# A fused cross-attention and MLP kernel: the MLP's rows turned one step earlier, its weights split from four whole blocks, its sums begun while a product runs

## The edit

A step j is one of the four of a tile.

- `hidden_round` of the next tile stands in step 0 (before: 1), `hidden_rest` in step 1 (before: 2), `norm` and `hidden_sums` of the tile after the next in step 3 (before: of the next tile, in step 0). `mid` is loaded two tiles ahead, in two DMAs; on the DMA queue a tile's transposes stand ahead of that load and behind the store of the tile before and the load of the residual, as before.
- `mid` and the raw weights lie as four blocks in one row, so that the high part of three blocks is one ScalarE operation and their low part one VectorE operation (before: two each). The scale of the weights is an operand of these, and `scale1` and `scale2` are gone; `postnorm_w` is no longer multiplied into `w1` but into the rows, in `norm`.
- The sums `peaks` and `levels`, which find the scales, are at the end of stage A, where the first quarter of `w1` is loaded too. The other quarters are loaded in the order of use; `w2`'s quarter j is split in step j, not in the step before.
- `up` signals after its blocks 1, 3 and 5, and the sums of `gather` wait for these one after the other.
- The first high part of a block no longer waits for a scaled copy, and neither do GpSimd's sums, which are of raw blocks.

```diff
+def weight_blocks(w, s, m_axis):
+
+
...
+    if m_axis:
+        return [rows[:, :, s * HALF + i * C:s * HALF + (i + 1) * C] for i in range(2)]
+    return [rows[:, 4 * s:4 * s + 4, i * C:(i + 1) * C] for i in range(2)]
...
+def load_blocks(sp, raw, halves, loaded):
+
+
+    r = raw.rearrange("p (b c m) -> p b c m", b=4, c=2)
+    sp.dma_start(r[:, 1:3].rearrange("p b c m -> p (b c) m"), halves[0]).then_inc(loaded, 16)
+    for b, part in ((0, halves[1][:, 0:2]), (3, halves[1][:, 2:4])):
+        sp.dma_start(r[:, b], part).then_inc(loaded, 16)
 
...
                 elif name == "dL":
-                    if not isinstance(b, int) or b < B - 1:
+                    if b < B - 1:
                         load_next(b + 1)
+                    else:
+                        sp.wait_ge(filled, at(B - 1, USES, "lT0"))
+                        sp.wait_ge(drained, at(B - 1, DRAINED, "zA1"))
+                        load_blocks(sp, inputs[:, :], weight_blocks(w1, 0, True), w1_first)
                 elif name == "dB":
...
+
+            def peaks():
+
+                dve.wait_ge(mlp_consts, 32)
+                dve.wait_ge(part_read, B)
+                dve.tensor_reduce(peak_w[:, 0:1], wmax[:, 0:B // 2], AX.X, ALU.max)
+                dve.tensor_reduce(peak_w[:, 1:2], wmax[:, B // 2:B], AX.X, ALU.max)
...
+                dve.tensor_copy(wide[:, :, :], peak_w[:, :].rearrange("p (c o) -> p c o", o=1).to_broadcast([P, 3, P])
+                                ).then_inc(level_step, 1)
...
+            def levels():
+
...
+                dve.tensor_scalar(pw_row[:, :], pw_row[:, :], inv[:, 3:4], 2.0 ** 8, ALU.mult, ALU.mult)
+                dve.tensor_scalar(up_inv[:, :], up_inv[:, :], 2.0 ** -20, None, ALU.mult)
...
+
+        raw1 = inputs[:, :], spare(w1_c), w1_odd[:, :], inputs[:, :]
+        raw2 = spare(w2_c), w2_odd[:, :], spare(w2_c), w2_odd[:, :]
+
+        def block_of(raw, s, i):
+
+            return raw[s][:, i * HALF:(i + 1) * HALF]
 
         def tokens(a, t):
...
             def load_mid(t):
                 after(sp, h_lo, t)
-                sp.dma_start(mid[:], tokens(mid_dram, t)).then_inc(mid_loaded, 16)
+                rows = tokens(mid_dram, t)
+                sp.dma_start(mid[:, 1:3].rearrange("p b n -> p (b n)"), rows[:, 0]).then_inc(mid_loaded, 16)
+                sp.dma_start(mid[:, 0:4:3], rows[:, 1].rearrange("p (b n) -> p b n", b=2)).then_inc(mid_loaded, 16)
 
             def transposes(t):
                 sp.wait_ge(h_lo, t + 1)
-                after(sp, up_filled, STEPS * (t - 1))
+                after(sp, up_filled, 3 * STEPS * (t - 1))
                 for v in range(2):
...
             load_mid(0)
-            for dst, src in ((pw[:], post_w), (b1c[:], b1), (b2_row[:], b2.partition_broadcast(P))):
-                sp.dma_start(dst, src).then_inc(consts_loaded, 16)
-            weights(0)
-            weights(1)
+            load_blocks(sp, raw1[1], weight_blocks(w1, 1, True), w1_loaded[1])
+            load_blocks(sp, raw2[0], weight_blocks(w2, 0, False), w2_loaded[0])
+            load_blocks(sp, raw1[2], weight_blocks(w1, 2, True), w1_loaded[2])
             transposes(0)
-            weights(2)
-            weights(3)
+            sp.wait_ge(w1_lo, 1)
+            load_blocks(sp, raw1[3], weight_blocks(w1, 3, True), w1_loaded[3])
+            load_blocks(sp, raw2[1], weight_blocks(w2, 1, False), w2_loaded[1])
+            load_mid(1)
+            sp.wait_ge(w2_lo, 1)
+            load_blocks(sp, raw2[2], weight_blocks(w2, 2, False), w2_loaded[2])
+            sp.wait_ge(w2_lo, 2)
+            load_blocks(sp, raw2[3], weight_blocks(w2, 3, False), w2_loaded[3])
+            sp.wait_ge(w1_lo, 3)
...
                     if pos == 6:
                         mm.then_inc(up_first, 1)
-                mm.then_inc(up_filled, 1)
+                    elif pos in (1, 3, 5):
+                        mm.then_inc(up_filled, 1)
 
...
-            pe.wait_ge(level_step, 3)
-            for i in range(3):
-                mm = pe.transpose(up_ps[:, 0:2, :].rearrange("p a n -> p (a n)")[:, i * P:(i + 1) * P], wide[:, i, :], idn[:])
...
                 act.wait_ge(normed, t * 2 + 2)
                 after(act, turned, t * 32)
-                act.activation(h16[:, 0, 0:2], mid[:, 0, :], ACT.Copy)
-                act.activation(h16[:, 0, 2], mid[:, 1, C:2 * C], ACT.Copy).then_inc(h_hi, 1)
+                act.activation(h16[:, 0, 0:3], mid[:, 1:4], ACT.Copy).then_inc(h_hi, 1)
...
                 act.activation(g16[:, j % 2, 0, 3:7], g_sum[:], ACT.Identity, scale=g_scale[:, 0:1]).then_inc(g_hi, 1)
 
-            def scale1(s):
-                act.wait_ge(raw_loaded[s % 2], 16 * (s // 2 + 1))
-                r = raw(w1_c, w1_odd, s)
-                for c in range(HC):
-                    part = r[:, c * HALF:(c + 1) * HALF]
-                    ins = act.activation(part, part, ACT.Identity, scale=pws[:, c:c + 1])
-                ins.then_inc(w1_scaled, 1)
-
-            def scale2(s):
-                act.wait_ge(raw_loaded[2 + s % 2], 16 * (s // 2 + 1))
-                r = raw(w2_c, w2_odd, s)
-                act.activation(r, r, ACT.Identity, scale=w2_scale[:, 0:1]).then_inc(w2_scaled, 1)
-
-            def high(s, w_c, blocks, scaled, lo, hi):
-
-                act.wait_ge(scaled, s + 1)
+            def high(s, w_c, raw, scale, loaded, lo, hi, used):
+
+
+                act.wait_ge(loaded[s], 48)
                 if s == STEPS - 1:
-                    act.wait_ge(lo, s)
-                act.activation(w_c[:, s, 0, 0:2].rearrange("p o (c m) -> p o c m", c=2), blocks(s)[4], ACT.Copy)
-                act.activation(two(w_c[:, s, 0, 2]), blocks(s)[3], ACT.Copy).then_inc(hi, 1)
-
-            def high_sums(s, w_c, w_sum, added, hi):
+                    act.wait_ge(lo, used)
...
+            def high_sums(s, w_c, w_sum, scale, added, hi):
                 act.wait_ge(added, 4 * s + 4)
-                act.activation(w_c[:, s, 0, 3:7], w_sum[:], ACT.Copy).then_inc(hi, 1)
+                act.activation(w_c[:, s, 0, 3:7], w_sum[:], ACT.Identity, scale=scale[:, 0:1]).then_inc(hi, 1)
+
+            def weights1(s):
+                high(s, w1_c, raw1, w1_scale, w1_loaded, w1_lo, w1_hi, 2)
+                high_sums(s, w1_c, w1_sum, w1_scale, w1_added, w1_hi)
+
+            def weights2(s):
+                high(s, w2_c, raw2, w2_scale, w2_loaded, w2_lo, w2_hi, 3)
+                high_sums(s, w2_c, w2_sum, w2_scale, w2_added, w2_hi)
 
...
             def tile(t, first=False, more=True):
                 for j in range(STEPS):
                     if first and j + 1 < STEPS:
-                        scale1(j + 1)
-                        high(j + 1, w1_c, blocks1, w1_scaled, w1_lo, w1_hi)
-                        scale2(j + 1)
-                        high_sums(j + 1, w1_c, w1_sum, w1_added, w1_hi)
+                        weights1(j + 1)
                     first_of_up(t, j)
+                    if first:
+                        weights2(j)
                     gelu(t, j)
                     if j == 1 and not first:
                         first_of_down(t - 1)
                     gelu_round(t, j)
-                    if first and j + 1 < STEPS:
-                        high(j + 1, w2_c, blocks2, w2_scaled, w2_lo, w2_hi)
-                        high_sums(j + 1, w2_c, w2_sum, w2_added, w2_hi)
-                    if j == 1 and more:
+                    if j == 0 and more:
                         hidden_round(t + 1)
 
             hidden_round(0)
-            act.wait_ge(scales_ready, 1)
...
             def norm(t):
-                dve.wait_ge(mid_loaded, t * 16 + 16)
-                for j in range(QB):
-                    dve.tensor_scalar(mid[:, j, :], mid[:, j, :], rms[:, bass.ds(t * QB + j, 1)], None,
-                                      ALU.mult).then_inc(normed, 1)
-
...
+                                             op0=ALU.mult, op1=ALU.mult).then_inc(normed, 1)
 
             def hidden_rest(t):
                 dve.wait_ge(h_hi, t * 2 + 1)
-                dve.tensor_tensor(h16[:, 1, 0:2].rearrange("p o n -> p (o n)"), mid[:, 0, :],
...
-            def low(s, w_c, w_sum, blocks, hi, lo):
+            def low(s, w_c, w_sum, raw, scale, hi, lo):
 
                 dve.wait_ge(hi, 2 * s + 1)
-                dve.tensor_tensor(w_c[:, s, 1, 0:2].rearrange("p o (c m) -> p o c m", c=2), blocks(s)[4],
-                                  w_c[:, s, 0, 0:2].rearrange("p o (c m) -> p o c m", c=2), ALU.subtract)
-                dve.tensor_tensor(two(w_c[:, s, 1, 2]), blocks(s)[3], two(w_c[:, s, 0, 2]), ALU.subtract)
+                dve.scalar_tensor_tensor(out=w_c[:, s, 1, 0:3].rearrange("p o n -> p (o n)"), in0=raw[s][:, HALF:4 * HALF],
+                                         scalar=scale[:, 0:1], in1=w_c[:, s, 0, 0:3].rearrange("p o n -> p (o n)"),
+                                         op0=ALU.mult, op1=ALU.subtract)
                 dve.wait_ge(hi, 2 * s + 2)
```

(196 more changed lines are left out.)

67 lines of the change are left out of this document (11 added, 56 removed).

## What the kernel has to compute

```
x  = softmax(q(x1) k(x2)) v(x2) + x1              # 16 batches, 256 rows, 512 columns
a  = attention(q from x, k and v from [ctx, x]) @ out_w + out_b + x   # 16 heads of 32
h  = a * rsqrt(mean(a**2) + 1e-6) * postnorm_w    # mid: a; x is the residual
y  = gelu(h @ mlp_w1 + mlp_b1) @ mlp_w2 + mlp_b2  # 512 -> 2048 -> 512
return y + x
```

## Where the time went without the edit

| | before |
|---|---|
| time, median of 3 | 2131.42 us |
| the profiled execution | 2133.21 us, span 2131.4 us, granted clock 0.941 |
| busy: TensorE, its weight loads | 1805.8 us (85%), 1657.4 us (78%) |
| busy: VectorE, ScalarE, GpSimd | 1429.1 us (67%), 1194.9 us (56%), 1113.0 us (52%) |

### Its profile

The page is one execution under the profiler, slowest core; times in us unless marked ns, Lnnn a source line. Parts: engine busy times, 40 slices in busy tenths (PEclk is TensorE's granted clock), DMA queues, the critical chain, the costliest instruction groups (busy, mean ns, idle before and its releaser), DMA issues. The chain is left out here.

```text
span 2131.4 us, 52654 instructions
## 1 busy us (share of the span) xinstructions
PE 1805.8 (85%) x20879; PEld 1657.4 (78%) x20879; DVE 1429.1 (67%) x2072; ACT 1194.9 (56%) x1910; POOL 1113.0 (52%) x836
## 2 busy tenths in 40 slices
PE   3889998989989989989989986324999999999998
PEld 2778888878878878878878886323998898898987
DVE  3477777777778777777777776445666566666655
ACT  3456666666666656656666665444444444444443
POOL 1366556656655665665665655445444443444443
PEclk8999999999999999999999997656999999999999
DMA  3367776676676666667666668511122312322230
GB/s 113 80 129 146 153 147 140 148 158 140 145 158 143 142 150 143 145 143 148 148 148 137 148 137 161 158 71 28 48 58 65 71 48 60 79 54 49 68 66 31
DMA packets 637388, 240.00 MB, mean 113 GB/s; under 512 B 595088, under 2 KB 595536, under 8 KB 637264
## 3 DMA queue, kind: packets, MB, share of 16 engines
q1 hardware_dynamic: 637264, 238.16, 50.3%
HBM read 64.05 MB, written 25.17 MB: 42 GB/s over the span
## 5 line engine op out<-in xcount | busy, mean ns | idle before, releaser
L388 POOL TENSOR_TENSOR prob_s<-prob,prob_s 128x1024 f16<-128x1024 f32 x192 | 433.2, 2268 | 225.1 <-ACT prob_s L382 220.2
L1174 PE MATMUL up_ps<-hTc,w_c 128*128 128x128 f16 x5376 | 343.8, 230 | 132.1 <-DVE u L1393 66.5
L777 ACT ACTIVATE prob<-bank_s,nmax 128x512 f32<-128x512 f32 x512 | 320.4, 687 | 228.8 <-DVE nmax L899 228.8
L1174 PEld LDWEIGHTS up_ps<-hTc,w_c 128*128 128x128 f16 x5376 | 335.8, 104 | 141.4 <-issue 106.3
L899 DVE TENSOR_REDUCE nmax<-bank_s 128x2 f32<-128x1024 f32 x256 | 307.6, 1218 | 89.2 <-PE bank_s L656 86.4
L1190 PE MATMUL down_ps<-w_c,g 128*128 128x256 f16 x2688 | 303.9, 273 | 2.6 <-DVE g L1408 2.5
L1190 PEld LDWEIGHTS down_ps<-w_c,g 128*128 128x128 f16 x2688 | 260.2, 98 | 32.1 <-DVE g L1408 3.2
L1506 POOL TENSOR_TENSOR g_sum<-g 128x256 f32<-128x256 f32 x64 | 52.5, 821 | 386.9 <-DVE g L1408 316.0
L1249 ACT ACTIVATE g<-u,b1c,up_inv 128x256 f32<-128x256 f32 x256 | 132.9, 590 | 199.8 <-DVE u L1393 199.8
L382 ACT ACTIVATE prob_s<-prob 128x1024 f16<-128x1024 f32 x192 | 202.8, 1058 | 1.6
L1388 DVE TENSOR_TENSOR u<-first_up,up_ps 128x512 f32<-128x512 f32 x64 | 44.0, 688 | 221.2 <-PE up_ps L1174 135.1
(11 more groups left out here) (215 smaller groups left out, 4445.6 us busy)
## 6 DMA issues: line engine op xcount, KB each, us to landing
ctx_raw<-in_ctx_in SPq DMA_DIRECT2D x16, 512.0 KB, 4.3
x_raw<-in_x SPq DMA_DIRECT2D x16, 512.0 KB, 4.7
lat_scratch<-lat SPq DMA_DIRECT2D x16, 512.0 KB, 2.8
w_part<-in_w SPq DMA_DIRECT2D x16, 512.0 KB, 4.4
lat_b<-lat_scratch SPq DMA_DIRECT2D x16, 512.0 KB, 4.1
mid_scratch<-lat_b SPq DMA_DIRECT2D x16, 512.0 KB, 3.6
mid<-mid_scratch SPq DMA_DIRECT2D x16, 512.0 KB, 4.4
res<-lat_scratch SPq DMA_DIRECT2D x16, 512.0 KB, 3.6
```

The source lines that it names most:

```text
L388: engine.tensor_tensor(prob_s[:, p % SLOTS, :, 1, :], prob[:, p % SLOTS], prob_s[:, p % SLOTS, :, 0, :], ALU.subtract).then_inc(low_at(b, ...
L777: act.activation(prob[:, p % SLOTS, i, :], bank_s[:, u % G, :], ACT.Exp, bias=nmax[:, u:u + 1]).then_inc(s_exp, 1)
L1174: mm = pe.matmul(up_ps[:, pos, i * P:(i + 1) * P], w1_c[:, j, wp, wo, m:m + P], hT[:, a, hp, 2 * ho + c, :], start=(n == 0 and c == 0), st ...
```

## Forecast, written ahead of the run

Stage B was taken as bound by TensorE and what makes it wait: 2131 - 46 (tiles 1 to 15, 58 less 12) - 52 (tile 0) = 2033 us; predicted 2034, 8 times in 10 between 2010 and 2066.

## Measured

New time over old: 0.984, so faster.

The changed kernel took 2097.77 us (median of 4 runs, 2096.44 to 2099.29) beside 2132.9 us before (4 runs, 2125.21 to 2139.15): 0.984 of the time, 95% interval 0.980 to 0.987. It is faster, but by 35 us where 97 were forecast, and it lies above the range that was given.

The account below looks back on a forecast made before the run.

Parts of the forecast that it names:

- The wait for the transposed rows: TensorE in tiles 1 to 15: 2.1 us stop plus 1.8 us slower clock a tile, 58 us, removed by splitting rows earlier.
- VectorE's fuller step 1: Moved splits and sums of product 2 end about 1601.3, product 3 began at 1600.74: 0.8 us a tile, 12 us back.
- The sums begun during a product: VectorE's sums in stage B: they end some 2 us earlier, but mostly hidden under the down product.
- Tile 0: Stage B's first tile, a chain of about 30 us a step: 18 estimated, product 0 some 7 earlier; 45 to 60 gained.
- No slower clock behind a short stop: TensorE in tiles 1 to 15: the stop of 0.8 us a tile brings no slower clock behind it.

## Afterwards

### Why the prediction was wrong

The main cause: in the MLP's tiles the time is set by a ring of three engines, not by TensorE and the one wait in front of it. VectorE's sums of a product lead to the GELU, this to GpSimd's sums, these to ScalarE's rounding, and ScalarE copies the next product's first block, which VectorE's next sums need, only behind that rounding. The ring measures 9.28 us where TensorE waits for it and 9.12 us in the last tile, TensorE's step of an up and a down product 9.3 us. The change left the ring as it was. With that one copy moved ahead of the rounding, the changed kernel took 2042.8 us in place of 2097.8, and TensorE's 24 stops for the sums in a stretch of 480 us (32.8 us) were gone.

- **The wait for the transposed rows costs 3.9 us a tile, with its slower clock, and the tile gets shorter by that when it goes.** The price was about right: over tiles 2 to 15 of the kernel before, the stop was 2.5 us on average, and the 84 matmuls behind it took 1.6 us more than their 4.85. The wait went, too: none is left in the changed kernel. The time did not. A tile took 41.7 us before and 42.0 after. As I read the two traces, the wait of the kernel before was also the pause in which the ring caught up with what stands in it beside its own work: rounding the next tile's rows (1.8 us on ScalarE), the results and the rows' rest on VectorE. Without the pause this work shows as stops for VectorE's sums: in every second tile 0.7 us before product 1 and mostly 2.3 before product 2, in the others about 1.2 before product 2, and in most tiles 1.2 before product 3. With the rows turned late again and all else as changed, the kernel took 2096.4 us: the same. With the copy moved ahead as well, so that the ring is open, the early turn was worth 11 us (2042.8 with it, 2054.2 without), and most of the wait for the transposes was gone even with the late turn. This step failed: it stands in the sum with 58 us, 46 of the 97 forecast once the next step is taken off, and tiles 1 to 15 took 4 us more than before.
- **VectorE's fuller step 1 costs 0.8 us a tile.** The stop before product 3 was there, mostly 1.2 us, and VectorE's results and the rows' rest did stand right ahead of the sums of product 2; I took this nearest cause for the whole of it. By the prediction's sum the results start 3.2 us after product 2 (1594.52 behind 1591.29) and the sums end 10.0 us after it. In the changed kernel the results started 4.9 us after it, as the sums of product 1 had waited for ScalarE's copy. With the copy moved ahead they started 2.7 us after it, the rest took 2.0 us and not 2.7, the sums ended 8.7 us after it, and TensorE did not stop. The sum in the prediction followed VectorE alone, and never asked when the other input of the sums, ScalarE's copy, arrives.
- **The sums begun during a product end 2 us earlier, mostly hidden.** Of the 64 times, they began before the product's end only twice. From 1500 to 1980 us VectorE waited 166.7 us before the first sum, 163.0 of them for that copy. In the kernel with the copy ahead they began before it 45 times, and 52.3 of the 69.7 us of that wait end with the product's blocks.
- **Tile 0 gives 45 to 60 us, taken as 52.** Nearly right, 10 us short of the 52: product 0 of tile 1 starts 46.5 us earlier (1488.63, now 1442.14), 3 of these because the second stage itself starts earlier, and product 1 starts 42.4 us earlier: between the two, the down product and product 1 itself now wait 2.7 and 3.1 us for VectorE. The middle steps took 24.8 us each where I estimated 18; the first and the last, of 13.6 us, made up for it.
- **No slower clock behind a short stop.** Right for stops of 0.6 to 1.9 us, behind which the 84 matmuls took 4.86 us. Not foreseen was a stop of 1.7 to 2.2 us before product 0 of every second tile, six in all, where TensorE's loop over two tiles turns. The profile shows nothing that it waits for; before the change it lay, as I read it, inside the wait for the transposes (3.1 us or so there at every second tile, 2.06 at most of the others). Behind the two longest of these six stops, 1.98 and 2.16 us, the slower clock came after all: 0.74 and 0.73, 6.5 and 6.3 us.

That the copy is held up by what stands ahead of it on its engine is what the Trainium skill states on the page "PSUM — Partial Sum Buffer", section "Engine vs sequencer instructions": "ScalarE/VectorE/GpSimdE queues are strict FIFO." The traces agree: in the changed kernel the copy needs 0.36 us and starts as the 1.15 us rounding ahead of it ends (1653.58 and 1.15, then 1654.64); with the copy ahead, where nothing holds it up, it starts 0.96 us after its product (1639.82 behind 1638.86), so its block is ready early.

What was left open: the parts of the gain in tile 0 were not taken apart, so how much is the scale folded into the split, how much the order of the loads and of the sums, isn't known. The kernel before was not run with the copy moved ahead, so that its wait for the transposes was the pause of the ring stays a reading of the traces.

### What to carry to other kernels

Before a wait is priced as a gain, follow each input of the next operation once round: if a loop of engines from step j to step j+1 is as long as the step of the busiest engine, removing a wait only moves it, and the pause that you remove may be what the loop recovered in. In an engine that works in order, look at what a short copy that another engine waits for stands behind; here moving one 0.36 us operation gave 55 us, more than the 35 of the whole change. And in a list of idle times, the releaser named is the last of several: when the one next to it ends 0.02 us earlier, a second buffer for the named one gives little (8 us here).

### What was not expected of the hardware

The clock did not go by the length of a stop alone. In the changed kernel TensorE stopped for 2.24 to 2.26 us before product 2 of seven tiles. Behind three of these stops the 84 matmuls took 6.5 us at a mean granted clock of 0.74 (part of the stretch at the level of 1.2 GHz, part at 2.4), behind four they ran at 1.00, the full 2.4 GHz, and took 4.9. One of each kind, and what ran behind a stop of 1.09 us, as stretches of the changed kernel:

```profile
1553.19:1559.68 6.49, 6.49 (x86) 6.48 (x87) 6.04 (x10) 4.49 (x8) 2.83 (x4) 0.74 0.00 0
1637.43:1642.30 4.87, 4.86 (x84) 4.69 (x84) 4.46 (x6) 3.15 (x6) 2.58 (x4) 1.00 0.00 0
1679.57:1684.30 4.73, 4.73 (x84) 4.69 (x84) 4.32 (x6) 3.15 (x6) 2.44 (x4) 1.00 0.00 0
```

The stop where TensorE's loop over two tiles turns was 1.67 to 2.16 us in the changed kernel. By the Trainium skill, page "Advanced Engine Details and Errata", section "Control Flow Timing", an unconditional branch takes about 51 ns. By this figure the branch would be a thirtieth of the stop or less, an estimate; no run here times the branch by itself, or shows what the rest of the stop is.
